# Row sums begun among the first weights, one scale for x, five weights split inside the first layer

**Profile.** How to read it: one execution, slowest core, us unless ns; L and a number is a source line. 1 busy time by engine, 2 the same in 40 slices (tenths; PEclk the granted TensorE clock), 3 DMA queues, 4 the chain that set the end, 5 groups by cost and what they waited for, 6 DMA issues and landing times.

```text
span 2391.4 us, 33792 instructions
## 1 busy us (share of the span) xinstructions
PE 2272.1 (95%) x12812; PEld 1156.5 (48%) x12812; DVE 1421.7 (59%) x2651; ACT 561.3 (23%) x743; POOL 194.9 (8%) x312
## 2 busy tenths in 40 slices
PE   8475999999999999999999999999999999999997
PEld 4333555554555555555554555555555554444443
DVE  5695555554466667777667466666666667333233
ACT  2594222222122221121124221222222223200000
POOL 0601110111000000000000000000000000011111
PEclk9787999999999999999999999999999999999998
DMA  8394767664044444444446034444444445134332
GB/s 294 141 393 173 249 231 247 237 216 149 1 150 115 123 119 117 119 115 117 116 111 205 1 115 118 117 118 119 118 121 121 121 110 164 50 135 148 138 134 98
DMA packets 121165, 345.72 MB, mean 145 GB/s; under 512 B 22047, under 2 KB 55839, under 8 KB 103171
## 3 DMA queue, kind: packets, MB, share of 16 engines
q1 hardware_dynamic: 106306, 293.46, 38.3%
q0 software_dynamic: 14768, 51.03, 6.2%
HBM read 210.34 MB, written 76.39 MB: 120 GB/s over the span
## 4 chain that ended last, share of the span: by engine, by line
PE 84%; DVE 5%; ACT 3%; issue 2%; POOL 2%; SPq 2%; DMA 1%; DVEq 0%; ACTq 0%; POOLq 0%
PE bank L787 46%; PE bank L727 22%; PE bank L700 7%; PE bank L712 5%; PE bank L748 2%; ACT junk L861 2%; SPq L450 2%; PE bank L645 1%; POOL xn L568 1%; DVE cmax L1244 1%; POOL xt L568 1%; ACT arow L943 0%; DMA v<-in_L_gnn_Wk 0%; DMA columns<-blocks 0%; DVE pT L1184 0%
## 5 line engine op out<-in xcount | busy, mean ns | idle before, releaser
L787 PE MATMUL bank<-v,pT 128*128 128x512 f16 x5376 | 1191.6, 380 | 3.9 <-issue 2.2
L787 PEld LDWEIGHTS bank<-v,pT 128*128 128x128 f16 x5376 | 524.6, 98 | 602.3 <-issue 8.0
L727 PE MATMUL bank<-xT,qT 128*128 128x512 f16 (+1 forms) x3168 | 617.4, 354 | 0.5 <-DVE qT L1221 0.5
L727 PEld LDWEIGHTS bank<-xT,qT 128*128 128x128 f16 x3168 | 293.2, 98 | 312.3 <-DVE qT L1221 1.0
L700 PE MATMUL bank<-w,xT 128*128 128x512 f16 x1056 | 241.1, 389 | 11.8 <-DVE v L1168 10.5
L903 ACT ACTIVATE pT<-columns 128x1408 f16<-128x1408 f32 x80 | 110.2, 1377 | 563.8 <-DMA columns<-blocks 563.8
L943 ACT ACTIVATE arow<-arow,negmax,const 128x2708 f32<-128x2708 f32 x44 | 116.3, 2643 | 371.1 <-DVE negmax L1262 196.4
L1122 DVE STREAM_TRANSPOSE blocks<-arow 128x2688 f32<-128x2688 f32 x40 | 119.1, 2978 | 121.2 <-ACT arow L943 121.2
L1197 DVE SCALAR_TENSOR_TENSOR pT<-bank,ascale,pT 128x512 f16<-128x512 f32 x132 | 89.8, 682 | 151.6 <-ACT pT L925 150.9
L700 PEld LDWEIGHTS bank<-w,xT 128*128 128x128 f16 x1056 | 104.5, 100 | 144.9 <-issue 23.7
L1244 DVE TENSOR_REDUCE cmax<-arow 128x1 f32<-128x512 f32 (+1 forms) x264 | 158.8, 615 | 2.5
(11 more groups left out here) (184 smaller groups left out, 1306.9 us busy)
## 6 DMA issues: line engine op xcount, KB each, us to landing
arow<-in_adj SPq DMA_DIRECT2D x71, 1354.0 KB, 6.7
columns<-blocks SPq DMA_DIRECT2D x640, 88.0 KB, 2.1
turned_adjacency<-pT SPq DMA_DIRECT2D x22, 1376.0 KB, 5.7
pT<-turned_adjacency SPq DMA_DIRECT2D x22, 1376.0 KB, 5.7
x_rows<-xn POOLq DMA_DIRECT2D x66, 256.0 KB, 2.4
x_turned<-xt SPq DMA_DIRECT2D x264, 64.0 KB, 4.6
xr<-x_rows POOLq DMA_DIRECT2D x66, 256.0 KB, 3.1
blocks<-x_turned SPq DMA_DIRECT2D x36, 256.0 KB, 5.2
```

The source lines that it names most:

```text
L727: last = nc.tensor.matmul(b[:, 0:w], qT[:, s, qh, k, :], xT[:, xh, k, 512 * c:512 * c + w], start=(n == 0), stop=(n == 3 * KD - 1))
L787: last = nc.tensor.matmul(out_bank[s][:, :], pT[:, s, ph * TILES + k, :], v16[:, k, vh, :], start=(k == 0 and ph + vh == 0), stop=(k == TI ...
```

**Old kernel.**

| what | value |
|---|---|
| time before, median of 3 runs | 2396.46 us |
| lowest to highest | 2392.91 to 2397.57 us |
| the profiled execution's own time | 2392.99 us |
| its span in the profile | 2391.4 us |
| busy in the span: TensorE / VectorE / ScalarE / GpSimd | 95% / 59% / 23% / 8% |
| TensorE busy, 0 to 240 us | 156.4 us |
| mean granted TensorE clock | 0.977 |

**Reference program.**

```python
deg = maximum((adj != 0).sum(-1), 1.0)
# layer 0: graph convolution, normalised by row sums of adj
d = (adj.sum(axis=1) + 1e-8) ** -0.5
x = layernorm(x + (d[:, None] * adj * d[None, :]) @ x @ W0.T + b0)
# layer 1: attention, scores multiplied by adj
s = (x @ WQ1) @ (x @ WK1).T * adj / sqrt(512)
x = layernorm(x + softmax(s) @ (x @ WV1))
# layer 2: attention, adj added twice
s = (x @ WQ2.T + bq2) @ (x @ WK2.T + bk2).T / sqrt(512) + adj + adj
x = layernorm(x + softmax(s) @ (x @ WV2.T + bv2))
# layer 3: graph convolution with degrees counted from adj
a = deg ** -0.5 * (adj + I) * deg ** -0.5      # broadcast as deg[:, None]
x = layernorm(x + relu((a @ x + x) @ W3 + b3))
```

**Patch.**

- Three weights are loaded before x, then W0, WQ1, two tiles of `adj`, WV2; WV1 and W3 later. Row sums have eight slots: two in `arow`, two in memory of `v16` that was idle, four where x was loaded. Tiles 2 to 9 of `adj`, then 0 and 1, which stay for layer 0, are summed first: four among the weight products, five in the pass over x, 13 after it.
- x gets one scale for all rows (a GpSimd reduction of its largest number, with that of W0), applied when ScalarE and VectorE split the turned tile; TensorE turns the tiles where they were loaded.
- Only W0 is split at the start. M2 and the turned WV2 are parked in DRAM; M1, M2, V1, V2 and V3 are units of work in layer 0's loop, three tiles each: largest number, GpSimd reduction, scale, high half, low half, store. The ring for x's return to layer 1 has 5 slots instead of 10.
- The power for the degree factors is taken in two parts (18 and 4 tiles), and their reduction over the partitions is a TensorE transpose and a product instead of GpSimd's.

```diff
-SUM_SLOTS = 6
+SUM_SLOTS = 8
-SUMMED_AT = (7, 14)
+SUMMED_AT = {3: 4, 7: 5, 11: 6, 15: 7, 19: 8}
+UNITS = 5
+MOST = 18
...
+        EARLY = [(2, 0), (3, 1), (4, 2), (5, 3), (6, 0), (7, 1), (8, 2), (9, 3), (0, 0), (1, 1)]
+        SUM_ORDER = EARLY + [(t, 4 + (t - 10) % 4) for t in range(10, TILES)]
+        UNIT_ORDER = (M1, M2, V1, V2, V3)
+        PARKED = {M2: 0, V2: 1}
...
 # SyncE, loop of layer 0
+                        if t % 3 == 1 and 3 < t <= 3 * UNITS + 1:
+                            unit_store(t // 3 - 1)
+                        if t % 3 == 1 and 3 < t < 3 * UNITS:
+                            unit_load(t // 3)
...
 # GpSimd
-            nc.gpsimd.partition_all_reduce(bound[:, :], amax[:, :], P, RMAX).then_inc(bounds_all, 1)
-            for n, which in enumerate(SPLIT_ORDER[:-1]):
-                pool.wait_ge(split_lo, n + 1)
-                pool.dma_start(split_dram[STORED[which]].rearrange("p (h n) -> p h n", h=2), split_at[n]).then_inc(split_stored, 16)
-            pool.wait_ge(x_scaled, 1)
-            for t in range(TILES):
-                at_least(pool, x_turned, t - 3)
-                nc.gpsimd.tensor_scalar(x_stage[t % 4], x_first(t), xscale[:, t:t + 1], None, ALU.mult).then_inc(x_staged, 1)
+            pool.wait_ge(job_taken, 8)
+            pool.dma_start(parked_dram[PARKED[M2]], slot(M2_SLOT)).then_inc(parked, 16)
+            pool.wait_ge(early_set, 1)
+            nc.gpsimd.partition_all_reduce(early_bound[:, :], early[:, :], P, RMAX).then_inc(early_all, 1)
+            pool.wait_ge(job_taken, 22)
+            pool.dma_start(parked_dram[PARKED[V2]], slot(WV2T)).then_inc(parked, 16)
...
+            nc.gpsimd.tensor_tensor(dis[:, 0:MOST], tmp[:, 0:MOST], mhalf[:, 0:MOST], ALU.pow).then_inc(pow_done, 1)
+            pool.wait_ge(pow_wanted, 2)
+            nc.gpsimd.tensor_tensor(dis[:, MOST:TILES], tmp[:, MOST:TILES], mhalf[:, MOST:TILES], ALU.pow).then_inc(pow_done, 1)
...
+                    if l == 0 and t % 3 == 1 and t < 3 * UNITS:
+                        which = UNIT_ORDER[t // 3]
+                        pool.wait_ge(bounds_set, t // 3 + 1)
+                        nc.gpsimd.partition_all_reduce(bound[:, which:which + 1], amax[:, which:which + 1], P, RMAX)\
+                            .then_inc(bounds_all, 1)
...
 # TensorE
+            turn_weights(W0)
             turn_weights(WQ1)
             turn_weights(WV2)
-            turn_weights(W0)
             pe.wait_ge(centred, 2 * KD)
             product(WQ1T, WK1T)
             pe.wait_ge(job_taken, job[0])
-            pe.wait_ge(split_lo, len(SPLIT_ORDER))
+            pe.wait_ge(split_lo, 1)
...
+                    pe.wait_ge(dmax_set, 1)
+                    nc.tensor.transpose(bank[4][0:2, 0:P], dmax[:, :], ident[:, :]).then_inc(dmax_turned, 1)
+                    pe.wait_ge(dmax_picked, 1)
+                    nc.tensor.matmul(bank[4][:, P:P + 2], ones[0:2, :], dtop[0:2, 1:3], start=True, stop=True).then_inc(dmax_all, 1)
...
 # ScalarE
+            for o in range(KD):
+                take_job(slot3(W0T)[:, o, :])
+            sum_abs(0)
             for o in range(KD):
                 take_job(slot3(WQ1T)[:, o, :], total=colsum[:, KD + o:KD + o + 1])
+            for o in range(KD):
+                take_job(slot3(WV2T)[:, o, :])
+            sum_abs(1)
             for o in range(KD):
                 take_job(slot3(M1_SLOT)[:, o, :], RSQRT_D)
+                if o == 0:
+                    act.wait_ge(scales_set, 1)
+                    nc.scalar.activation(first_halves[:, 0, :], slot(W0T), ACT.Copy, scale=early_scale[:, 0:1]).then_inc(split_hi, 1)
+                elif o < 3:
+                    sum_abs(o + 1)
...
+                    if l == 0 and t % 3 == 2 and t < 3 * UNITS:
+                        unit_hi(t // 3)
...
 # VectorE
+            nc.vector.tensor_reduce(early[:, 1:2], xabs[:, :], AX.X, ALU.max)
+            sum_row(0)
+            dve.wait_ge(job_taken, 14)
+            nc.vector.tensor_reduce(early[:, 0:1], slot(W0T), AX.X, ALU.max, apply_absolute_value=True).then_inc(early_set, 1)
+            sum_row(1)
+            centre(WQ1T, KD, 18)
+            dve.wait_ge(early_all, 1)
+            powers(early_bound[:, :], early_scale[:, :], early_inv[:, :], W_TOP)
+            dve.drain().then_inc(scales_set, 1)
+            sum_row(2)
+            dve.wait_ge(split_hi, 1)
+            nc.vector.scalar_tensor_tensor(first_halves[:, 1, :], slot(W0T), early_scale[:, 0:1], first_halves[:, 0, :],
+                                           ALU.mult, ALU.subtract).then_inc(split_lo, 1)
+            sum_row(3)
...
+                    if l == 0 and t <= 3 * UNITS:
+                        if t % 3 == 0 and t:
+                            unit_low(t // 3 - 1)
+                        if t % 3 == 1:
+                            unit_largest(t // 3)
+                        if t % 3 == 2:
+                            unit_scale(t // 3)
```

More of the change, by code:

```diff
@@ L137, in graph_layers @@
         inv = sb("inv", [P, 6])
+        early = sb("early", [P, 2])
+        early_bound = sb("early_bound", [P, 2])
+        early_scale = sb("early_scale", [P, 2])
+        early_inv = sb("early_inv", [P, 2])
         dmax = sb("dmax", [P, 2])
-        dbound = sb("dbound", [P, 2])
+        dtop = sb("dtop", [2, 3])
         dscale = sb("dscale", [P, 1])
@@ L188, in x_first, with x_ring, x_arrival_slot, x_arrived @@
             return xr[:, t, :]
-        x_stage = [xn[:, 0, :], xn[:, 1, :], xt[:, 0, :], xt[:, 1, :]]
-        def x_arrival_slot(t):
-            r, half = t % X_RING, X_RING // 2
+        def x_ring(l):
+            return X_RING // 2 if l == 1 else X_RING
+        def x_arrival_slot(l, t):
+            r, half = t % x_ring(l), X_RING // 2
             return (blocks_flat, columns_flat)[r // half][:, (r % half) * D:(r % half + 1) * D]
-        def x_arrived(t):
-            return x_arrival_slot(t).rearrange("p (i k n) -> p i k n", i=GROUPS, k=KD)
+        def x_arrived(l, t):
+            return x_arrival_slot(l, t).rearrange("p (i k n) -> p i k n", i=GROUPS, k=KD)
         def x_arrivals(l, t):
[L203 to L211, removed]
+            r = t % x_ring(l)
+            before = sum(len(range(r, TILES, x_ring(j))) for j in range(1, l) if r < x_ring(j))
+            return 16 * (before + t // x_ring(l) + 1)
+        EARLY = [(2, 0), (3, 1), (4, 2), (5, 3), (6, 0), (7, 1), (8, 2), (9, 3), (0, 0), (1, 1)]
+        SUM_ORDER = EARLY + [(t, 4 + (t - 10) % 4) for t in range(10, TILES)]
+        FIRST_FREE = {4: 5, 5: 10, 6: 16, 7: 20}
+        def slot_users(n):
+            return [m for m in range(n) if SUM_ORDER[m][1] == SUM_ORDER[n][1]]
         def sum_slot(i):
@@ L217, in sum_slot, with sum_loaded @@
             if i < 4:
-                return (blocks_flat, columns_flat)[i - 2][:, 0:N]
-            return pT_whole[:, (i - 4) * N:(i - 3) * N]
+                return whole[1][:, 2 * KD * D + (i - 2) * N:2 * KD * D + (i - 1) * N]
+            if i < 6:
+                return (blocks_flat, columns_flat)[i - 4][:, 0:N]
+            return pT_whole[:, (i - 6) * N:(i - 5) * N]
+        def sum_loaded(n):
+            t, i = SUM_ORDER[n]
+            if t < 2:
+                return a_in[i], 16
+            return a0_in[i], 16 * len(slot_users(n)) + (A_TAIL if is_tail(t) else 16)
         def v_whole(t):
@@ L235, in halves @@
             return slot(i).bitcast(F16).rearrange("p (h n) -> p h n", h=2)
[L237 to L242, removed]
+        WQ1, WK1, WV2T, WK1T, WQ2, WK2, W0T = range(7)
+        WV2, W0 = 10, 15
+        M2_SLOT, WQ1T, M1_SLOT = WK1, WQ2, WV2
+        UNIT_SLOT = M1_SLOT
+        UNIT_ORDER = (M1, M2, V1, V2, V3)
+        PARKED = {M2: 0, V2: 1}
+        unit_halves = columns_flat[:, 0:KD * D].bitcast(F16).rearrange("p (h n) -> p h n", h=2)
+        first_halves = w16[:, :, :, :].rearrange("p h k n -> p h (k n)")
         bank = [ctx.enter_context(nc.psum_tensor(f"bank{i}", [P, 512], F32)) for i in range(8)]
@@ L254, in group_bank @@
             return turn_bank[(s * CHUNKS + g) % 4]
-        w_in = {i: sem(f"w_in{i}") for i in (WK1, WQ2, WK2, WV2, W0, WQ1, WV1, W3)}
+        w_in = {i: sem(f"w_in{i}") for i in (WK1, WQ2, WK2, WV2, W0, WQ1)}
         small_in = sem("small_in")
+        bias_in = sem("bias_in")
         x_in = [sem(f"x_in{i}") for i in range(len(X_FIRST) + 2)]
@@ L269, in graph_layers @@
         centred = sem("centred")
+        parked = sem("parked")
+        unit_in = sem("unit_in")
+        early_set = sem("early_set")
+        early_all = sem("early_all")
+        dmax_set = sem("dmax_set")
+        dmax_turned = sem("dmax_turned")
+        dmax_picked = sem("dmax_picked")
+        dmax_all = sem("dmax_all")
         bounds_set = sem("bounds_set")
@@ L384, in _, with load_weight @@
             sp.dma_start(bcol[:, 1, :], bk2.rearrange("(k p) -> p k", p=P), allow_slow_non_contiguous=True).then_inc(small_in, 16)
```

(176 more changed lines are left out.)

64 lines of the change are left out of this document (10 added, 54 removed).

**Predicted.** TensorE, busy throughout from 240 to 520 us, was taken to bound layer 0's loop and what follows, leaving the start to shrink: 2396.5 - 57 (51 from row sums ending earlier, 6 from degree factors) + 3 = 2342 us, 2326 to 2362 in 8 of 10.

**Outcome.** Faster: a run takes 2.3% less time than it did.

The changed kernel takes 2339.14 us (median of 4 runs, 2336.32 to 2341.05) against 2394.68 us of the kernel before in the same comparison (4 runs): ratio 0.9768, 95% interval 0.9749 to 0.9787, so 55.5 us less. The profiled execution took 2338.15 us with a span of 2336.6 us.

The account below looks back on a forecast made before the run.

Parts of the forecast that it names:

- TensorE is busy without a break: Loop of layer 0 and what follows: TensorE busy from 240 to 520 us, so the change acts on the start.
- the start: Everything ahead of the first aggregation, which began at 209.17 us: 57 us shorter in all.
- the units: Five weights split inside layer 0's loop: allowed to cost 3 us, given room on VectorE and slack on TensorE.
- The last weight product: Weight stage before x: product ends near 62 us, row sums delaying the query weight's centring; x first turned at 63.
- The pass over x: Turning and splitting x with five row sums in it: about 33 us, ending at 96.
- The 13 row sums behind the pass: After the x pass: 2.96 us each, the last ending near 136 us, 51 us earlier than 187.7.
- The degree factors: After the last row sum: split power and TensorE reduction halve roughly 12.5 us, giving 6 us more.
- The strongest way to end slower: Layer 0: GpSimd switching gaps, 5.67 and 7.20 us, reach TensorE for five units; 64 us lost, 2404 us; slower 0.03.

**Why the prediction was right.**

The prediction was 2342 us, and 2339.14 us was measured. It said that TensorE is busy without a break from the first aggregation on, so that the change acts on the start alone, and that the start becomes 57 us shorter while the five weights cost 3 us inside layer 0. The main cause of the outcome is the first half of that: the first aggregation starts at 154.56 us instead of 209.17, 54.6 us earlier, and the 2182 us behind it stay the same.

Where the 54.6 us come from, by the traces: x is first turned 22.6 us earlier (87.96 to 65.32 us); from there to the end of the last row sum it takes 75.4 us instead of 99.8, 24.4 us less; and from there to the first aggregation 13.9 us instead of 21.4, 7.6 us less. (A row sum is the sum over one tile of 128 rows of `adj`; the units are the five weights that are split inside layer 0.) Runs that undid one part show what carries each term:

- Five splits put back ahead of x delayed the first aggregation by 13.9 us and the time by about 16 us (ratio 0.9837 against 0.9768, times 2393 us); 2.1 us of that is a wait of TensorE for a tile of `adj` behind the first aggregation. With GpSimd's scaling of x put back alone the ratio was 0.9765: that part of the change brought nothing by itself. Before, the trace has GpSimd's gap (7.2 us) right behind the five stores of split weights that stood ahead of x on its queue; in the run with the scaling put back and no such stores the gap, 8.5 us, ran beside the weight products. No run put back both.
- With no row sum among the weights the first aggregation was 12.4 us later; with two sums instead of five in the pass over x, 7.8 us later. At the end of the last row sum these are 12.1 and 7.5 us, so 4.8 of the 24.4 us are left, and they are the pass itself: with two sums in it, it took 37.6 us before and 32.6 us in the changed kernel. Before, GpSimd set its pace: it began to scale only 1.7 us ahead of TensorE, at 1.55 us a tile, and TensorE, which needs 1.3 us a tile where nothing holds it (3.9 us for three tiles in the run with two sums in the pass), still waited for it at 118.77 us. With the scaling put back in the changed kernel GpSimd began 5.5 us ahead, and TensorE never waited for it.
- With the degree factors' reduction and power put back on GpSimd alone the first aggregation was 6.5 us later, and the stage from the last row sum to the first split of `adj` 7.7 us longer.

Together the four parts that count are 40.6 us. The other 14.0 are not isolated by a run and are read from the traces: the largest numbers, scales and GpSimd gap between the weight products and x (58.3 to 64.6 and 80.4 to 88.0 us before, 13.9 us), the 5 us of the pass, and 1.8 us by which the six splits before (15.7 us) were longer than the five put back, less the 7 us by which the weight stage became longer: 13.7 us.

That 2342 came within 3 us of 2339.14 is in part luck: the start was put 57 us shorter and became 54.6, the units were put at 3 us and cost none, and the sum began at 2396.5 us where the kernel before took 2394.68 in this comparison. Inside the start the terms were off as follows.

- The last weight product was put near 62 us, held by a centring (VectorE's subtraction of a column mean from a turned weight) that the row sums delay, and x at 63. The product ended at 64.67 us and x was turned at 65.32. The sums were not what held it: with all sums taken out of the weight stage it ended at 64.64 us. The weight WV2 landed only at 46.6 us, behind x and two tiles of `adj`; with the sums out and WV2 loaded ahead of those two tiles the product ended at about 57.5 us and the first aggregation came 6.3 us earlier than with the sums out alone. In the change the late weight and the centring stand side by side: WV2 is turned by 50.28 us, and the centring behind two row sums ends at 49.5 us. In three of the other runs the centring came last, and x was turned at 64.2 to 65.6 us where five splits did not stand between.
- The pass over x was put at 33 us, ending at 96, and took 34.9, ending at 100.17.
- The 13 row sums behind the pass were put at 2.96 us each, ending near 136 us. At 2.96 us they would end at 134.5; the 40 us from 96 to 136 are 3.1 us each, which is also what the 20 sums before took (125.55 to 187.7 us). They took 40.5 us, 3.1 each, so this term was right in its total; the end at 140.7 is late because x and the pass were. In the changed kernel 3.6 of the 40.5 us are a wait of the last two sums for their tile of `adj`, which was asked for only when the fourth sum before it had freed its memory and then took 11.6 us.
- The degree factors were to give back 6 us and gave 7.6.

The strongest way to end slower was that GpSimd's switching between reduction and power, five times, reaches TensorE in full, 5.67 and 7.20 us each time. The switching was there, and none of it reached TensorE. The gap behind the reduction was 8.7 to 10.4 us, more than the 7.20 assumed, and VectorE waited 19.3 us in all for the powers inside layer 0. But the tile of `adj` that VectorE was splitting is needed a tile later, 16 us on, and TensorE waited for none of it. The gap ahead of the reduction ran while GpSimd was idle. The trace shows the loading instruction of GpSimd (MODIFY_POOL_CONFIG) at 194.4 us and the power at 204.78. The Trainium skill says of this, in "GPSIMD Engine Reference", section 2.1 Instruction dispatch, that the first call to a freshly loaded kernel pays about 6 us. The reduction before (192.2 to 198.05 us) agrees; going back to the power or to the scaling took 10.4 and 8.5 us here, and the measurement decides.

**What to carry to other kernels.**

Where one engine is busy without a break from some moment on, price a change by how much earlier that moment comes, and follow every operation ahead of it by one question: does it stand in the chain, or beside it? Work moved into a later loop is free as long as what waits for it is needed a tile later; here 25 us of VectorE and five switches of GpSimd between two kinds of operation cost nothing that the traces show. When two things hold the same start, here a late load and a delayed centring within a microsecond of each other, taking away one moves nothing: without the row sums that delay the centring the product ended where it had, and only the run without both showed what they cost (the load alone was not moved).

**What the runs showed of the hardware that had not been expected.**

- GpSimd's gap when it changes from a reduction over the partitions to an elementwise operation was 7.2 and 8.5 us (scaling of x, before and put back) and 8.7 to 10.4 us (power), the other way 5.85 us (192.2 to 198.05 us). Where GpSimd had nothing else to do, the switch ran ahead of its wait: in the first unit MODIFY_POOL_CONFIG stands at 187.3 us, and in the five units the reduction starts 0.1 to 0.9 us behind VectorE's largest number.
- The granted clock of TensorE at the start of the pass over x was 0.50 to 0.55 for 8 us behind 30.3 idle us (before), 0.50 for the first 3.9 us behind 14.2 idle us (five splits put back), and 1.00 behind 0.7 idle us (the changed kernel); 0.50 is the lower of its two levels, 1.2 GHz. With the splits put back the pass took 1.6 us longer than in the changed kernel. Before, the slow stretch was made good, since TensorE had caught up with GpSimd by 109.5 us.
- A maximum of two columns over 128 partitions by way of TensorE took 1.5 us from the columns to the first power of two (142.30 to 143.84 us), where GpSimd's way took 6.3 us (192.19 to 198.45 us).
